# A decoder layer on eight cores: GpSimd's long instructions cut into pieces, new orders for four engines, and the last expert added from PSUM

## The chip, the cores and the metric

One Trainium2 chip, eight cores. Each core computes 8 of the 64 sequences of the batch; nothing is exchanged between cores. The metric is the device time in microseconds of the slowest core.

## The reference

A pre-norm decoder layer on x (64 x 128 x 128, float32), with a context of 120 keys for each sequence:

```python
x = x + attn(layernorm(x))               # 16 heads of 8, rotary q and k, ALiBi bias, causal
x = x + cross_attn(layernorm(x), ctx)    # one head of 128, masked by length
x = x + moe(layernorm(x))

def moe(x):                              # router: sigmoid, 2 of 4 groups, 4 of 16 experts
    h = einsum('td,edf->etf', x, gate_w)
    u = einsum('td,edf->etf', x, up_w)
    y = einsum('etf,efd->etd', silu(h) * u, down_w)
    routed = einsum('td,te->td', y, combine)
    return routed + silu(x @ sh_gate_w) * (x @ sh_up_w) @ sh_down_w
```

The shared part has width 256 and is computed as two more experts of width 128 with weight 1. All 16 experts are computed for all rows, and `combine` is zero for those not chosen.

## The kernel before, in words

All engines run at once, each through a queue of steps that is written out by hand as a table: `TENSOR_ORDER`, `VECTOR_ORDER`, `SCALAR_ORDER`, `POOL_ORDER` (GpSimd), lines 76 to 113. A step is a name and a number, `C4.7` is step C4 for sequence 7. The same name in two tables is the two engines' part in it. An engine never overtakes in its own table; between engines semaphores order the work. SyncE issues the loads, the stacks and the output in a fixed order (L337 to L382), GpSimd issues no DMA.

The 8 sequences of a core are 4 quarters of 2 and 2 chunks of 4. The steps:

- A0, N1, A1, AQ, AK, AV, A3, B3, A4, B4 (number: quarter): the first norm, the projections with rotation, and the split of q and k into three bf16 parts. ScalarE makes the first two parts, GpSimd (A4, L424) the third of q and VectorE (A4, L657) the third of k. SyncE then puts each quarter's parts into a "stack" by six DMAs (L346 to L350), each waiting for its parts (the order is q0k0, q0k1, q1k0, q1k1, q0k2, q2k0). FL are fills of the stacks' mask rows.
- S, M, T, V (S, T, V: unit, 4 heads of one sequence, 32 units; M: sequence): scores and their row maxima (L664), the maxima transposed, scores again transposed and exponentiated (L527), the product with V. S.0, S.8, S.16 and S.24 wait for the stack of their quarter (L849).
- U, C1 to C3 (number: sequence): normalisation, output projection, residual. N2, C4 to C7: second norm and cross attention. N3: third norm. The norms' scaling is L612 on VectorE; the power -1/2 for it is L398 on GpSimd.
- W: each gate and up weight is split into a high part (ScalarE) and a low part `raw - high` (GpSimd, L450), a third of the 18 experts at a time, six instructions of 768 columns.
- L3, R, K0 to K3 (number: chunk): x transposed and split, router logits, and the choice of experts on VectorE (L721 to L763; `comb` at the end).
- E (number: 18 x chunk + place): six matmuls of 512 columns (L969 to L971), tanh on ScalarE (L567), two operations on VectorE (L768 and L774) that give the gated product.
- F (same numbering): four 128-column down matmuls (L982), ScalarE scales them by `comb` in four slices (L583), or copies the two shared experts unscaled in one instruction (L585), into one of two buffers (`qr`, `kr`), and GpSimd adds 512 columns to the running sum `x2` (L474). SyncE stores a chunk when its 18 sums are done (L381).
- KW: warming matmuls on ones, so many as the number says; they fill waits of TensorE.

Chunk 0's experts begin while chunk 1 is still in attention; chunk 1's experts run alone at the end. From the 19th expert on two sets of PSUM banks are used in turn. The places are mapped to experts by `EXPERT_ORDER`; a shared expert is first, and the last but one, of each chunk. The sum of expert i waits for the sum of expert i-1, and the scaling of expert i for the sum of i-2.

Of the kernel before, what the change touches and what calls it, by code (L numbers as in the profile page):

```python
# [68 lines left out]
THIRDS = 3  # L69

def steps(table):
# [9 lines left out]
    C5.2 S.27 T.16 KW.2 C4.3 KW.1 T.17 C5.3 C6.2 S.28 V.16 C7.2 C6.3 T.18 V.17 C7.3 KW.1 V.18 S.29 T.19 KW.4 S.30 V.19 KW.2 L3.0 C1.4 S.31 KW.1 T.20
    M.6 R.0 T.21 C2.4 E.0 V.20 T.22 C3.4 T.23 V.21 E.1 F.0 V.22 V.23 T.24 E.2 T.25 M.7 C1.5 F.1 T.26 E.3 C2.5 V.24 F.2 C3.5 E.4 F.3 V.25 V.26 T.27 E.5
    T.28 C4.4 F.4 V.27 C4.5 E.6 F.5 C5.4 T.29 V.28 E.7 T.30 F.6 T.31 V.29 E.8 F.7 V.30 V.31 C5.5 E.9 C6.4 C6.5 F.8 C7.4 C7.5 E.10 C1.6 F.9 C1.7 E.11
    C2.6 C2.7 F.10 C3.6 C3.7 E.12 F.11 E.13 C4.6 C4.7 F.12 C5.6 C5.7 E.14 C6.6 F.13 C6.7 C7.6 C7.7 E.15 F.14 E.16 L3.1 F.15 E.17 R.1 F.16 E.18 F.17
# [7 lines left out]
    S.19 S.20 C5.1 C7.0 S.21 C1.2 S.22 N3.0 C7.1 S.23 C3.2 M.4 C1.3 S.24 N2.2 N3.1 S.25 C3.3 S.26 M.5 C5.2 N2.3 S.27 C5.3 S.28 C7.2 C7.3 S.29 N3.2
    N3.3 S.30 C1.4 L3.0 S.31 M.6 K0.0 K1.0 E.0 K2.0 E.1 K3.0 E.2 M.7 C1.5 C3.4 E.3 C3.5 E.4 N2.4 N2.5 E.5 E.6 C5.4 E.7 E.8 C5.5 E.9 C7.4 C7.5 E.10
    C1.6 N3.4 C1.7 N3.5 E.11 C3.6 C3.7 E.12 N2.6 N2.7 E.13 C5.6 C5.7 E.14 C7.6 C7.7 E.15 N3.6 N3.7 E.16 L3.1 E.17 K0.1 K1.1 E.18 K2.1 E.19 E.20 K3.1
    E.21 E.22 E.23 E.24 E.25 E.26 E.27 E.28 E.29 E.30 E.31 E.32 E.33 E.34 E.35
# [3 lines left out]
    FL.0 A1.0 A1.1 A3.0 B3.0 A4.0 AV.0 B4.0 FL.1 A1.2 B3.1 FL.4 FL.5 VW.0 AV.1 A3.1 B4.1 VW.1 A3.2 A4.1 A1.3 FL.8 FL.9 B3.2 M.0 A4.2 T.0 T.1 A3.3 T.2  # L99
# [972 lines left out]
```

## Time and profile before

| | us |
|---|---|
| median of 3 runs | 189.68 |
| lowest, highest | 189.41, 191.09 |
| the profiled execution, its own time | 190.65 |
| its span, slowest core (5) | 188.6 |
| spans of the other cores | 185.1 to 187.6 |

The span reaches from the first to the last instruction of a core; 2.05 us of the profiled execution's time lie around it. All rows are of core 5. PE is TensorE (PEld its weight loads), DVE VectorE, ACT ScalarE, POOL GpSimd, SPq the queue of SyncE. A matmul on float32 operands stands as two instructions.

### The profile page before, as it was taken

Reading aid. Unit: us, or ns where it says so; the run is one execution under the profiler, and the core shown is the slowest. Engines: PE = TensorE matmul, PEld = TensorE weight load, DVE = VectorE, ACT = ScalarE, POOL = GpSimd, SP = SyncE. Lnnn points to the kernel's source line nnn. Section 1 sums busy time; section 2 is a strip of 40 time slices with the busy share of each in tenths; the row PEclk is TensorE's granted clock in tenths of the full one; section 3 lists DMA queues with packets and bytes.
Section 4 is the critical chain, followed back from the end, with each engine's and each line's share of the span. In section 5 each row is a group of like instructions: output and inputs, shape, how many; then the busy total and the mean of one; then the engine's idle time right before and its main releaser. Section 6 shows DMA issues by size and latency. Waiting matters only on the chain.

```text
span 188.6 us, 3978 instructions; the slowest of 8 cores (185.1 to 188.6 us)
## 1 busy us (share of the span) xinstructions
PE 167.2 (89%) x1365; PEld 135.0 (72%) x1365; DVE 136.7 (72%) x349; ACT 118.3 (63%) x303; POOL 99.6 (53%) x139
## 2 busy tenths in 40 slices
...
GB/s 120 181 134 117 124 130 244 145 176 181 50 120 235 2 7 0 1 4 0 2 5 0 0 3 2 0 0 0 3 0 56 2 0 0 3 0 2 3 0 57
DMA packets 10732, 9.95 MB, mean 53 GB/s; under 512 B 1792, under 2 KB 10304, under 8 KB 10304
## 3 DMA queue, kind: packets, MB, share of 16 engines
...
q10 hardware_dynamic: 424, 0.36, 0.6%
q8 instruction: 11, 0.18, 0.4%
...
HBM read 5.99 MB, written 0.52 MB: 35 GB/s over the span
## 4 chain that ended last, share of the span: by engine, by line
PE 43%; DVE 23%; POOL 8%; DMA 7%; ACT 7%; issue 7%; SPq 2%; POOLq 1%; ACTq 1%; DVEq 0%
PE pY L982 8%; DMA stacks<-split 5%; PE pV L982 4%; POOL xw L474 3%; PE pV L899 3%; POOL rstd L398 3%; DMA xl<-x_dram 2%; PE pH L969 2%; DVE x L612 2%; PE pX L779 2%; DVE th L768 2%; PE pH L971 2%; PE pH L970 2%; PE pU L971 2%; PE pU L969 2%
## 5 line engine op out<-in xcount | busy, mean ns | idle before, releaser
L474 POOL TENSOR_TENSOR xw<-qr,xw 128x512 f32<-128x512 f32 x18 | 23.0, 1277 | 22.7 <-ACT qr L585 14.7
L474 POOL TENSOR_TENSOR xw<-kr,xw 128x512 f32<-128x512 f32 x18 | 23.1, 1283 | 21.4 <-ACT kr L583 20.9
L768 DVE SCALAR_TENSOR_TENSOR th<-th,pH 128x512 f32<-128x512 f32 x27 | 18.4, 682 | 15.8 <-ACT th L567 15.6
L982 PE MATMUL pY<-w_d,xn1T 128*128 128x128 f32 x216 | 28.7, 276 | 0.0
L982 PEld LDWEIGHTS pY<-w_d,xn1T 128*128 128x128 f32 x216 | 27.1, 191 | 1.3 <-issue 0.2
L664 DVE TENSOR_REDUCE mx<-pS 128x4 f32<-128x512 f32 x32 | 21.9, 683 | 5.9 <-PE pS L856 5.6
L527 ACT ACTIVATE PT<-pT 128x512 f32<-128x512 f32 x32 | 19.0, 595 | 11.0 <-PE pT L885 10.8
L567 ACT ACTIVATE th<-pH 128x512 f32<-128x512 f32 x27 | 16.3, 605 | 8.4 <-PE pH L971 7.9
L774 DVE SCALAR_TENSOR_TENSOR xn1T<-th,pU 128x512 f32<-128x512 f32 x27 | 18.5, 687 | 1.9 <-PE pY L982 1.1
L583 ACT ACTIVATE qr<-pY,comb 128x128 f32<-128x128 f32 x56 | 16.1, 375 | 3.5 <-PE pY L982 2.6
L885 PE MATMUL pT<-stacks 120*128 120x128 bf16 x128 | 15.9, 225 | 0.4 <-ACT PT L527 0.4
L856 PE MATMUL pS<-stacks 120*128 120x128 bf16 x128 | 12.8, 224 | 3.1 <-DMA stacks<-split 1.8
L398 POOL TENSOR_TENSOR rstd<-mv,mhalf 128x1 f32<-128x1 f32 (+1 forms) x20 | 12.5, 623 | 4.5 <-DVE mv L607 2.9
L786 PE MATMUL pV<-ones_r 128*128 128x256 f32 (+1 forms) x51 | 13.0, 383 | 1.0 <-POOL mone L388 1.0
L583 ACT ACTIVATE kr<-pV,comb 128x128 f32<-128x128 f32 x36 | 10.3, 371 | 5.4 <-PE pV L982 3.0
L969 PE MATMUL pH<-x3h,gate_l 128*128 128x512 f32 x27 | 13.0, 483 | 0.7 <-DVE th L768 0.6
L856 PEld LDWEIGHTS pS<-stacks 120*128 120x128 bf16 x128 | 8.0, 99 | 7.3 <-DVE mx L664 3.9
L583 ACT ACTIVATE kr<-pY,comb 128x128 f32<-128x128 f32 x36 | 10.3, 372 | 4.3 <-PE pY L982 1.8
L885 PEld LDWEIGHTS pT<-stacks 120*128 120x128 bf16 x128 | 10.8, 101 | 2.2 <-issue 1.5
L899 PE MATMUL pV<-PT,Vs 128*9 128x128 f32 x256 | 12.3, 279 | 0.0
...
L982 PEld LDWEIGHTS pV<-w_d,xn1T 128*128 128x128 f32 x72 | 10.1, 205 | 1.5 <-DVE xn1T L774 0.7
...
## 6 DMA issues: line engine op xcount, KB each, us to landing
...
```

The source lines that it names most:

```text
L398: pool.tensor_tensor(dst, var, mhalf[:, 0:var.shape[1]], ALU.pow).then_inc(signal, 1)
L474: pool.tensor_tensor(so_far, yw[i % 2], so_far, ALU.add).then_inc(s.acc_ok, 1)
L527: act.activation(PT[:, i % 2, :], pT[:, :], ACT.Exp).then_inc(s.p_ok, 1)
L583: last = act.activation(yw[i % 2][:, q, :], bank[:, q * SEQ:(q + 1) * SEQ], ACT.Copy, scale=comb[:, m, q, e:e + 1])
L664: dve.reduce_max(mx[:, b % 2, u * HU:(u + 1) * HU], pS[:, :].rearrange("p (j k) -> p j k", j=HU), AX.X).then_inc(s.mx_ok, 1)
L768: dve.scalar_tensor_tensor(act_a[:, i % 2, :], th[:, i % 2, :], 1.0, H_BANK[SECOND[i]][:, :], ALU.add, ALU.mult).then_inc(s.a_ok, 1)
L774: dve.scalar_tensor_tensor(gb[:, i % 2, :], act_a[:, i % 2, :], 0.5, U_BANK[SECOND[i]][:, :], ALU.mult, ALU.mult).then_inc(s.g_ok, 1)
L856: last = pe.matmul(pS[:, j * SEQ:(j + 1) * SEQ], Qs[b // QB][0:ROWS, h, seq], Ks[b // QB][0:ROWS, h, seq], start=True, stop=True)
L885: last = pe.matmul(cols, Ks[b // QB][0:ROWS, h, seq], Qs[b // QB][0:ROWS, h, seq], start=b >= BY_CHOICE, stop=True)
L899: last = pe.matmul(pV[j * TILE:j * TILE + VC, u * SEQ:(u + 1) * SEQ], Vs[:, b // NB, b % NB, u * HU + j, :], PT[:, i % 2, j * SEQ:(j + 1) ...
L969: pe.matmul(bank, lo[:, e, :], x3h[:, m], start=True, stop=False)
L982: last = pe.matmul(Y_BANK[SECOND[i]][:, q * SEQ:(q + 1) * SEQ], gb[:, i % 2, q * SEQ:(q + 1) * SEQ], w_d[:, e, :], start=True, stop=True)
```

## The change

1. The low parts (W) are made in eighteen pieces of 256 columns instead of six of 768.
2. GpSimd's sum of an expert is made in two halves of 256 columns (two sequences each). A half waits for the same half of the expert before. ScalarE waits for both halves where it waited for the sum.
3. `EXPERT_ORDER` ends with the second shared expert instead of expert 15, so the last of a chunk has no scale.
4. The last expert of chunk 1 is not copied by ScalarE and added by GpSimd: VectorE adds it straight from PSUM, in two halves. SyncE stores the first half of chunk 1 and ScalarE's queue the second.
5. All four tables are new.

```diff
-EXPERT_ORDER = [EXPERTS, *range(EXPERTS - 1), EXPERTS + 1, EXPERTS - 1]
+EXPERT_ORDER = [EXPERTS, *range(EXPERTS), EXPERTS + 1]
+PIECES = 3
@@ SyncE, behind the loads @@
-            for m in range(CHUNKS):
-                sp.wait_ge(s.acc_ok, (m + 1) * ALL_E)
-                sp.dma_start(out_c[m], x2[:, m * NB:(m + 1) * NB, :]).then_inc(s.out_ok, 16)
-            sp.wait_ge(s.out_ok, 16 * CHUNKS)
+            sp.wait_ge(s.acc_ok, 2 * ALL_E)
+            sp.dma_start(out_c[0], x2[:, 0:NB, :]).then_inc(s.out_ok, 16)
+            sp.wait_ge(s.last_ok, 1)
+            sp.dma_start(out_c[1][:, 0:QB], x2[:, NB:NB + QB, :]).then_inc(s.out_ok, 16)
+            sp.wait_ge(s.out_ok, 16 * (CHUNKS + 1))
@@ GpSimd, step W @@
-                    pool.wait_ge(s.high_ok, i + 1)
-                    pool.tensor_tensor(lo[:, third(i), :], raw[:, third(i), :], hi[:, third(i), :].bitcast(F32), ALU.subtract).then_inc(s.low_ok, 1)
+                    w, p = divmod(i, PIECES)
+                    size = ALL_E // THIRDS // PIECES
+                    piece = slice(third(w).start + p * size, third(w).start + (p + 1) * size)
+                    pool.wait_ge(s.high_ok, w + 1)
+                    pool.tensor_tensor(lo[:, piece, :], raw[:, piece, :], hi[:, piece, :].bitcast(F32), ALU.subtract).then_inc(s.low_ok, 1)
@@ GpSimd, step F @@
-                        pool.wait_ge(s.acc_ok, i)
...
-                    so_far = x2[:, m * NB:(m + 1) * NB, :]
-                    pool.tensor_tensor(so_far, yw[i % 2], so_far, ALU.add).then_inc(s.acc_ok, 1)
+                    e, p = divmod(i, 2)
+                    m, place = divmod(e, ALL_E)
...
+                        pool.wait_ge(s.acc_ok, 2 * (e - 1) + p + 1)
+                    so_far = x2[:, m * NB + p * QB:m * NB + (p + 1) * QB, :]
+                    pool.tensor_tensor(so_far, yw[e % 2][:, p * QB:(p + 1) * QB], so_far, ALU.add).then_inc(s.acc_ok, 1)
@@ ScalarE, step F @@
-                        act.wait_ge(s.acc_ok, i - 1)
+                        act.wait_ge(s.acc_ok, 2 * (i - 1))
@@ ScalarE, behind its last step @@
+            act.wait_ge(s.last_ok, 2)
+            act.dma_start(out_c[1][:, QB:NB], x2[:, NB + QB:2 * NB, :]).then_inc(s.out_ok, 16)
@@ VectorE, step F (F.35 alone) @@
+                if step == "F":
+                    dve.wait_ge(s.y_ps, i + 1)
+                    for p in range(2):
+                        dve.wait_ge(s.acc_ok, 2 * (i - 1) + p + 1)
+                        half_of = x2[:, i // ALL_E * NB + p * QB:i // ALL_E * NB + (p + 1) * QB, :]
+                        y = Y_BANK[SECOND[i]][:, p * QW:(p + 1) * QW].rearrange("p (b d) -> p b d", b=QB)
+                        dve.tensor_tensor(half_of, y, half_of, ALU.add).then_inc(s.last_ok, 1)
@@ TensorE, step E, i == 0 @@
-                        pe.wait_ge(s.low_ok, 2 * THIRDS)
+                        pe.wait_ge(s.low_ok, 2 * THIRDS * PIECES)
```

Of the tables, the stretches that the prediction speaks of, before (-) and after (+); F of GpSimd now counts halves, W pieces:

```diff
 VectorE, start and first quarters
-    A0.0 A0.1 N1.0 FL.2 N1.1 FL.3 AQ.0 AK.0
+    A0.0 N1.0 A0.1 FL.2 FL.3 N1.1 AQ.0 AK.0
-    S.8 A4.2 M.1 S.9 AK.3 S.10 C1.0 S.11 FL.11 S.12
+    S.8 M.1 S.9 AQ.3 S.10 C1.0 S.11 A4.2 S.12
 TensorE, around the third quarter's first scores
-    S.15 T.9 V.8 C2.1 S.16 C4.0 T.10 C3.1 V.9 M.3 S.17
+    T.9 S.15 V.8 C2.1 T.10 C3.1 C4.0 S.16 V.9 M.3 T.11
 TensorE, from chunk 0's last norm to its experts, and chunk 1's norms
-    F.11 E.13 C4.6 C4.7 F.12 C5.6 C5.7 E.14
+    C4.6 F.11 C5.6 E.13 C4.7 F.12 C6.6 C5.7 E.14
 TensorE, around chunk 1's routing
-    R.1 F.16 E.18 F.17 E.19 E.20 F.18 E.21 F.19 F.20
+    R.1 F.16 E.18 E.19 F.17 E.20 F.18 F.19 E.21 E.22
 TensorE, end
-    F.30 E.33 F.31 F.32 E.34 F.33 E.35 F.34 F.35
+    F.30 E.32 F.31 E.33 E.34 F.32 F.33 E.35 F.34 F.35
 ScalarE, end
-    F.31 F.32 E.34 E.35 F.33 F.34 F.35
+    E.33 E.34 F.32 F.33 E.35 F.34
 GpSimd, second and third norms and lows of chunk 0
-    N2.0 M.3 MK.3 MK.4 N2.1 XW.0 XW.1 W.0 C6.0 A4.3 C6.1 N3.0 M.4 W.1 N3.1 M.5 N2.2 W.2 N2.3 XW.2 W.3 C6.2 C6.3 M.6 XW.3 N3.2 N3.3 W.4 W.5 M.7 F.0 F.1
+    N2.0 A3.3 M.3 N2.1 C6.0 W.3 W.4 XW.0 W.5 XW.1 N3.0 C6.1 M.4 A4.3 N3.1 W.6 W.7 W.8 N2.2 N2.3 M.5 XW.2 XW.3 W.9 W.10 W.11 C6.2 C6.3 N3.2 N3.3 M.6 W.12 W.13 W.14 W.15 W.16 W.17 F.0 F.1 M.7
 GpSimd, last norms of chunk 1
-    N2.6 F.9 N2.7 F.10 F.11 XW.6 C6.6 C6.7 XW.7 F.12 F.13 N3.6 N3.7 F.14
+    N2.6 N2.7 XW.6 F.20 XW.7 F.21 F.22 C6.6 F.23 F.24 F.25 C6.7 N3.6 F.26 N3.7 F.27
```

The KW steps hold 62 warming matmuls before and 59 after. VectorE's order around the two routings is the same in both.

## Rows read from the trace of the kernel before

**Rows 1.** Head of the page.

```profile
span 188.6 us, 3978 instructions; the slowest of 8 cores (185.1 to 188.6 us)
```

**Rows 2.** Page, part 1: busy us, share of the span, instructions.

```profile
PE 167.2 (89%) x1365; PEld 135.0 (72%) x1365; DVE 136.7 (72%) x349; ACT 118.3 (63%) x303; POOL 99.6 (53%) x139
```

**Rows 3.** Timeline, TensorE: start, us, instruction [idle before <- releaser].

```profile
45.62 0.40 PE L856 MATMUL pS<-stacks 120*128 120x128 bf16 x4 [1.81 <-DMA stacks<-split]
...
73.38 0.66 PE L779 MATMUL pY<-q_sb,x 128*128 128x128 f32 x4 [1.07 <-DVE x L612]
...
121.45 0.33 PE L779 MATMUL pX<-q_sb,xn 128*128 128x128 f32 x1 [1.24 <-DVE xn L612]
131.84 0.66 PE L779 MATMUL pX<-q_sb,x 128*128 128x128 f32 x4 [1.55 <-DVE x L612]
...
144.73 0.52 PE L969 MATMUL pS<-x3h,gate_l 128*128 128x512 f32 x1 [1.84 <-DVE th L768]
...
182.13 1.16 PE L982 MATMUL pV<-w_d,xn1T 128*128 128x128 f32 x8 [0.55 <-DVE xn1T L774]
```

**Rows 4.** Timeline, VectorE: operations that took long.

```profile
57.07 1.26 DVE L612 TENSOR_SCALAR x<-xw,mv,rstd 128x128 f32<-128x128 f32 x1
...
71.50 1.82 DVE L612 TENSOR_SCALAR x<-xw,mv,rstd 128x128 f32<-128x128 f32 x1 [0.16 <-POOL rstd L398]
...
85.65 1.12 DVE L763 SCALAR_TENSOR_TENSOR comb<-score,trec 128x64 f32<-128x64 f32 x1
...
120.12 1.28 DVE L612 TENSOR_SCALAR xn<-x,mv,rstd 128x128 f32<-128x128 f32 x1 [0.76 <-POOL rstd L398]
...
137.49 1.15 DVE L728 TENSOR_TENSOR top_a<-choice 128x32 f32<-128x32 f32 x1
...
141.28 1.35 DVE L742 TENSOR_TENSOR geq<-geq,late_sb 128x64 f32<-128x64 f32 x1
```

**Rows 5.** Timeline, GpSimd: what ran beside two of them.

```profile
71.43 3.58 POOL L450 TENSOR_TENSOR up_l<-up_raw,up_h 128x768 fp32r<-128x768 f32 x2
...
120.05 1.26 POOL L474 TENSOR_TENSOR xw<-qr,xw 128x512 f32<-128x512 f32 x1
```

**Rows 6.** Groups by line and form: count | busy us, mean ns | idle before.

```profile
L429 POOL TENSOR_TENSOR xl<-xl,rows_sb 128x256 f32<-128x256 f32 x4 | 2.9, 725 | 0.0
...
L768 DVE SCALAR_TENSOR_TENSOR th<-th,pH 128x512 f32<-128x512 f32 x27 | 18.4, 682 | 15.8 <-ACT th L567 15.6
L612 DVE TENSOR_SCALAR x<-xw,mv,rstd 128x128 f32<-128x128 f32 x8 | 6.2, 776 | 1.1 <-POOL rstd L398 1.1
...
L612 DVE TENSOR_SCALAR xn<-xl,mv,rstd 128x128 f32<-128x128 f32 x8 | 2.4, 338 | 0.9 <-POOL rstd L398 0.9
...
L644 DVE TENSOR_TENSOR kr<-pY,k_sb 128x256 f32<-128x256 f32 x4 | 1.7, 414 | 0.0
```

**Rows 7.** Timeline, all engines, the end.

```profile
178.24 1.05 PE L982 MATMUL pV<-w_d,xn1T 128*128 128x128 f32 x8
...
183.15 1.26 POOL L474 TENSOR_TENSOR xw<-qr,xw 128x512 f32<-128x512 f32 x1
183.32 1.14 ACT L583 ACTIVATE kr<-pV,comb 128x128 f32<-128x128 f32 x4 [1.12 <-PE pV L982]
184.55 1.26 POOL L474 TENSOR_TENSOR xw<-kr,xw 128x512 f32<-128x512 f32 x1
185.84 0.39 SPq L381 DMA_DIRECT2D out_dram<-xw  x1
```

**Rows 8.** Timeline, SyncE: the six issues of quarter 3's stack.

```profile
28.79 9.71 SPq L350 DMA_DIRECT2D stacks<-split  x6
```

**Rows 9.** Timeline, VectorE: A4.2 and S.11.

```profile
33.68 0.57 DVE L657 TENSOR_TENSOR split<-kr,split 128x256 bf16<-128x256 f32 x1
...
37.32 0.69 DVE L664 TENSOR_REDUCE mx<-pS 128x4 f32<-128x512 f32 x1
```

**Rows 10.** Windows: us, busy PE PEld DVE ACT POOL, PEclk, DMA share, GB/s.

```profile
46.00:48.00 2.00, 2.00 (x21) 1.36 (x19) 1.50 (x4) 0.60 (x1) 0.00 (x0) 0.52 0.14 44
```

More of the change, by code:

```diff
@@ L81 @@
[L81 to L84, printed above, removed]
@@ new lines @@
+    T.15 S.21 V.14 C7.1 V.15 C2.2 S.22 KW.2 C1.3 M.4 S.23 C3.2 C2.3 KW.3 C3.3 KW.8 S.24 C4.2 KW.2 C4.3 M.5 C5.2 C5.3 S.25 T.16 KW.1 C6.2 KW.2 S.26
+    C6.3 T.17 C7.2 C7.3 V.16 T.18 S.27 V.17 KW.3 T.19 V.18 S.28 V.19 L3.0 S.29 M.6 C1.4 T.20 S.30 R.0 T.21 E.0 T.22 V.20 V.21 V.22 C2.4 T.23 E.1 F.0
+    V.23 T.24 C3.4 S.31 E.2 C1.5 T.25 F.1 E.3 M.7 C2.5 F.2 C3.5 T.26 E.4 V.24 V.25 F.3 T.27 E.5 F.4 T.28 V.26 V.27 C4.4 C4.5 E.6 F.5 T.29 C5.4 C5.5
+    E.7 F.6 V.28 T.30 C6.4 C6.5 E.8 F.7 V.29 V.30 C7.4 E.9 F.8 T.31 C1.6 C7.5 E.10 V.31 F.9 C1.7 C2.6 E.11 F.10 C2.7 C3.6 C3.7 E.12 C4.6 F.11 C5.6
@@ L92 @@
[L92 to L95, printed above, removed]
+    A0.0 N1.0 A0.1 FL.2 FL.3 N1.1 AQ.0 AK.0 FL.6 A3.0 A0.2 A0.3 AQ.1 A4.0 N1.2 AK.1 N1.3 FL.7 FL.10 FL.11 A3.1 AK.2 AQ.2 S.0 S.1 A4.1 S.2 S.3 A3.2 S.4
@@ new lines @@
+    M.0 S.5 S.6 S.7 AK.3 S.8 M.1 S.9 AQ.3 S.10 C1.0 S.11 A4.2 S.12 M.2 A3.3 S.13 C3.0 S.14 C1.1 S.15 N2.0 C3.1 S.16 M.3 C5.0 S.17 N2.1 A4.3 S.18 C5.1
+    S.19 C7.0 S.20 C1.2 N3.0 S.21 C7.1 S.22 C1.3 M.4 N3.1 C3.2 C3.3 S.23 N2.2 N2.3 S.24 C5.2 C5.3 S.25 M.5 S.26 C7.2 C7.3 S.27 N3.2 N3.3 S.28 S.29
+    C1.4 L3.0 S.30 M.6 K0.0 K1.0 E.0 K2.0 E.1 K3.0 E.2 S.31 C1.5 E.3 M.7 C3.4 C3.5 E.4 N2.4 N2.5 E.5 E.6 C5.4 C5.5 E.7 E.8 C7.4 E.9 C7.5 C1.6 E.10
+    C1.7 N3.4 N3.5 E.11 C3.6 C3.7 N2.6 E.12 N2.7 C5.6 E.13 C5.7 E.14 C7.6 C7.7 E.15 N3.6 N3.7 E.16 L3.1 E.17 K0.1 K1.1 E.18 K2.1 E.19 E.20 K3.1 E.21
@@ L96 @@
+    E.22 E.23 E.24 E.25 E.26 E.27 E.28 E.29 E.30 E.31 E.32 E.33 E.34 E.35 F.35
 """)
 SCALAR_ORDER = steps("""
[L99 to L101 removed]
@@ L113 @@
+    W.16 W.17 F.0 F.1 M.7 F.2 F.3 XB.3 XW.4 N2.4 XW.5 MK.5 N2.5 MK.6 F.4 F.5 F.6 F.7 MK.7 F.8 F.9 C6.4 F.10 F.11 F.12 C6.5 N3.4 F.13 F.14 F.15 N3.5
+    F.16 F.17 F.18 F.19 N2.6 N2.7 XW.6 F.20 XW.7 F.21 F.22 C6.6 F.23 F.24 F.25 C6.7 N3.6 F.26 N3.7 F.27 F.28 F.29 F.30 F.31 F.32 F.33 F.34 F.35 F.36
+    F.37 F.38 F.39 F.40 F.41 F.42 F.43 F.44 F.45 F.46 F.47 F.48 F.49 F.50 F.51 F.52 F.53 F.54 F.55 F.56 F.57 F.58 F.59 F.60 F.61 F.62 F.63 F.64 F.65
+    F.66 F.67 F.68 F.69
 """)
```

39 lines of the change are left out of this document (17 added, 22 removed).

## The prediction

> **What bounds the kernel now.** I read the page's head with the spans of the cores first, then its busy line, then the idle times of TensorE in order of time, and then, for each idle time, what VectorE and GpSimd did in it.
>
> The time is that of the slowest core, and the cores lie within 3.5 us of each other [rows 1]. TensorE is busy 89% of the span [rows 2], but that includes warming matmuls that only fill idle time (62 in the order's KW steps). From the first expert matmul on (about 76 us) the queue of TensorE is nearly solid: it holds 36 experts at about 2.27 us each (six 512-column matmuls, four down matmuls), and what it stands still there is added to the end one for one. Ahead of that point the kernel is a chain of short steps that hop between TensorE, VectorE, ScalarE and GpSimd, with VectorE the fullest.
>
> The idle times that matter are few [rows 3]: 1.81 us before the first score matmul of the third quarter (a DMA), 1.07 before the first expert's transposes, 1.24 and 1.55 in the second chunk's norms, 1.84 at its routing, 0.55 at the end. The other cores show the same ones (the four long ones after 60 us within 0.2 us), and the DMA one at anything from nothing to 1.8; the one at the end on some only.
>
> Behind all but the DMA one and the last stands the same picture. A small VectorE operation that takes 0.34 us when alone (the scaling by mean and deviation, L612, 338 ns over eight) [rows 6] takes 1.26, 1.82 and 1.28 us ahead of them (1.28 once more at 130.51), and two tiny router operations (L728, L742) take 1.15 and 1.35 [rows 4]. Each began while GpSimd was inside a long tensor_tensor and ended about 0.09 us after it: 120.12 + 1.28 = 121.40 against 120.05 + 1.26 = 121.31, and 71.50 + 1.82 = 73.32 against the end of the first of two pieces, 71.43 + 1.79 = 73.22 [rows 4, 5]. So VectorE waits for one GpSimd instruction to end, and not for the second one queued behind it. The excess is 8 x (776 - 338) = 3.5 us in the eight scalings of the third norm alone [rows 6], and about 1 us in each of L728, L742 and L763 [rows 4]: over 6.5 us, mostly on the path.
>
> **The lows in eighteen pieces, the sums in halves.** A GpSimd instruction of 768 columns takes 1.79 us, one of 512 takes 1.26 [rows 5]; one of 256 takes 0.725 (L429, nearest in form) [rows 6]. VectorE can therefore be held for at most some 0.73 + 0.09 where it was held up to 1.79 + 0.09 or 1.26 + 0.09: 1.1 us less at a low, 0.5 to 0.6 less at a sum. GpSimd itself pays 18 x 0.725 - 6 x 1.79 = 2.3 us more for the lows, and 2 x 0.725 - 1.26 = 0.19 per expert. For the sums I cost that at nothing: GpSimd needs 1.45 per expert against TensorE's 2.27, and a half waits only for the same half of the expert before, so the 0.13 us between two chained sums (183.15 + 1.26 to 184.55) [rows 7] goes. If the cover were gone it would be 0.19 x 35 = 6.7 us. The lows end at about 75.0 now (71.43 + 3.58 [rows 5]), and the first expert matmul waits for all of them; with six pieces behind the last norm of the first chunk, instead of two long ones, this takes 6 x 0.725 = 4.35 instead of 3.58. As the path beside it gets faster, I charge 0.3 us here (ends 0 and 1.5).
>
> **The orders.** Read against the idle times, place by place:
> - Third norm of sequence 3, before the router (N3.3): was held 1.48 us too long. Now a copy for the row maxima (M.6) stands between GpSimd's last power and the pieces, and a piece is short. Gain 1.2 (ends 0.4 and 1.5).
> - N2.1 and N3.0, around 50 and 57 us: held behind the 1.8 us lows (1.26 - 0.34 = 0.92 at 57.07 [rows 4]; at 50 I take 0.8, the nearest row). Behind N2.1 GpSimd now has a power that waits for ScalarE, behind N3.0 another. Gain 1.7 together (ends 0 and 2).
> - The combine weights (L763, 1.12 instead of 0.23 [rows 4]): one half instead of a whole sum; 0.4 (ends 0 and 0.6).
> - N2.7: TensorE now puts C4.7 behind E.13 instead of beside C4.6, so 1.4 us of matmuls cover the wait, and GpSimd has a short addition of 128 columns behind the power. I take the whole idle time, 1.2 (ends 0.6 and 1.24).
> - N3.7: half a sum stands between the powers of N3.6 and N3.7 and half a sum after, so these come earlier. Gain 1.2 of the 1.55 (ends 0.5 and 1.5).
> - The second routing: L728 and L742 are held 0.6 less each, 1.2 together. Against it, E.21 now stands behind F.19, which needs the product of E.19, not only its first half: one more VectorE operation of 0.69 us. Net 0.5 (ends -0.7 and 1.8).
> - Third quarter's stack. SyncE's six issues begin at 28.79 and end at 38.50 [rows 8]. Its last two wait for the third parts of K and Q. VectorE's A4.2 (L657, at 33.68) is moved from before M.1 to behind S.11 (L664, at 37.32, ends 38.0 [rows 9]), so K's third part is there near 38.4 instead of 34.25, and the fifth issue, which had three others to follow, goes some 2.4 us later, the 1.15 MB of up weights behind it too. TensorE has T.10, C3.1 and C4.0 in front of S.16 now (about 1 us). I charge 0.8 (ends 0 and 3).
> - The start: the first norm no longer waits behind the second load (up to 1 us sooner), but two mask fills now stand before the second norm and hold GpSimd. I take 0 (ends 0.5 lost and 1 gained). On GpSimd the fourth quarter's q2 moves behind M.4, some 3 us later, about as much as its stack had to spare; I take 0 (ends 0 and 1.5 lost).
>
> **The end.** Before: the last down matmuls end at 182.13 + 1.16 = 183.29, ScalarE scales until 184.46, GpSimd adds until 185.81, and the output is issued at 185.84 [rows 3, 7]. After: the shared expert is last and needs no scale, so VectorE adds straight from PSUM. Its nearest row is a PSUM-and-SBUF tensor_tensor of 256 columns, 0.414 us [rows 6]. ScalarE now does the copy F.33 ahead of the tanh E.35: the copy can start when its matmuls end, 178.24 + 1.05 = 179.29, and ends 1.14 later at 180.43 [rows 7]; 0.6 of tanh and 1.4 of VectorE lead to 182.5, so the last down matmuls end at 183.7. Expert 34 is now a scaled one: four slices, 1.14 us, from 181.6 (where TensorE has it) to 182.75; GpSimd's halves of it end at 183.5 and 184.2. VectorE then adds 183.75 to 184.15 and 184.2 to 184.6, and the last issue is at 184.65 instead of 185.84: 1.2 gained (ends 0.6 and 1.8). The output's second half is half as long and has its own queue; I count nothing for that.
>
> The trace shows that a VectorE operation with one operand in PSUM is not held: L768 means 682 ns over 27, with GpSimd adding beside many of them [rows 6]. The Trainium skill, SBUF — State Buffer, section "SBUF: two separate sides", says the port pair is given to one instruction for its whole length, and takes in VectorE operations in a 2-port mode or with two SBUF inputs. By that rule the new final add, with one input in PSUM, runs beside GpSimd's second half and the issue is at 184.65; if it did take the pair, its first half would wait until 184.2 and the issue would be near 185.0. The trace agrees with the rule.
>
> **The sum.** Gains of the places ahead of the end: 1.2 + 1.7 + 0.4 + 1.2 + 1.2 + 0.5 = 6.2; charges 0.3 + 0.8 = 1.1; so 5.1. Where a wait goes, the next release is seldom far behind (all queues were reordered, and each place is priced alone), so I take two thirds, 3.3. With the end's 1.2 that is 4.5 us. The profiled execution took 190.65 (span 188.6, 2.05 around it), so it would be 186.15; it stood 0.97 above the median of the runs, 189.68, and against that the forecast is 185.2 us.
>
> **The rivals.**
> 1. Every held VectorE operation on the path is freed, the whole 6.2 without discount or charges, and the end's 1.2 besides with 0.7 more back from the shorter idle time (after the stop behind the DMA this core's clock is granted at 0.52 [rows 10], 1.2 instead of 2.4 GHz, and shorter stops spare it that). About 8 in all at most, 7 as a value: 182.7. For it: no queue past 76 us has another limit. Against: GpSimd's pieces are more in number, so more VectorE operations meet one. Chance 0.14.
> 2. The holds only change place: twice as many GpSimd instructions, as much GpSimd time or more, so the path meets as many of them, and the new orders' own waits eat the rest. Then only the end remains: 189.68 - 1.2 = 188.5. For it: the profile's hold is set by whichever instruction is running, and GpSimd's work grows by 2.3 + 6.7 = 9 us. Against: both the rows' lengths and the places speak of shorter holds. Chance 0.18.
> 3. The slower side: the late third part of K. From the point where the stack of quarter 3 lands later than about 46.6 (45.6 now, plus 1 of cover), TensorE stands still over 2 us on every core, and after such a stop its clock is granted at half: 0.52 in the stretch behind the stop on this core [rows 10]. Price: issue 2.4 later, less 1.0 of cover, plus 1.7 of half clock (3.4 us at half rate) on cores that had none, is 3.1; the same at the fourth quarter, whose q2 comes later by about its slack: 0.2 and another 1.7 of clock, 1.9. Together 5.0 against the 4.5 gained: 190.2. Chance 0.09.
>
> **How the numbers follow.** Forecast 0.59, rivals 0.14, 0.18 and 0.09. The forecast's own range is 183.6 to 187.3. The whole range is 182.6 to 189.0: it holds the forecast, most of rivals 1 and 2, and leaves out rival 3. A measurement of this kernel tells about 1% from no change, here 1.9 us, so the bound is 187.8. Faster by over 1%: the forecast, rival 1, and a few hundredths of rival 2, 0.76. Within 1%: most of rival 2 and a tail of the forecast, 0.16. Slower: rival 3 without its mild half, 0.08.
>
> **What would show it.** In the profile of the changed kernel: eighteen L-rows of lows near 0.7 us and about 70 halves near 0.7; L612, L728 and L742 never over about 0.8; TensorE without the 1.24 and 1.55 us waits, with the routing one at 1.5 to 2; the first expert's transposes waiting under 0.4; the last output issued 1.2 us after the last down matmul or less, where it is 2.55 now. Wrong would be: a score matmul of the third or fourth quarter waiting over 2 us for its stack; the first expert matmul waiting for a low; VectorE held as long in total as before; or GpSimd's sums trailing so that ScalarE's copies wait for them in the solid part.

## The result, and the profile after

The changed kernel takes **183.27 us** (median of 4 runs, 182.17 to 183.29) beside 189.55 us for the kernel before on the same chip (4 runs, 188.41 to 191.09): a ratio of 0.9663, 95% interval 0.9615 to 0.9712. That is 6.3 us less where 4.5 were forecast; it lies in the stated range, 1.9 us under the forecast and near the value of rival 1 (182.7). Single cores differ in the clock that TensorE is granted, and both kernels have cores that keep 2.4 GHz from S.0 to their last down matmuls: the span of such a core is 185.1 us in before (core 1) and 178.7 to 178.9 in the changed kernel (cores 6 and 1), 6.2 to 6.4 less. So the gain is not one of the clock.

The page of the changed kernel, slowest core (2), its head and busy line [rows 1, 2]:

```profile
span 181.4 us, 4054 instructions; the slowest of 8 cores (178.7 to 181.4 us)
PE 165.7 (91%) x1362; PEld 135.3 (75%) x1362; DVE 132.1 (73%) x351; ACT 117.5 (65%) x302; POOL 106.9 (59%) x185
```

GpSimd has 46 instructions and 7.3 us of work more than before, VectorE two instructions more and yet 4.6 us less. Where VectorE's time went is in the groups of instructions by line and form, core 2 (columns: busy us, mean ns; idle before). They answer to [rows 6] and [rows 4, 5]; L612 is now L620, L728 is L736, L742 is L750, L763 is L771, L450 is L454, L474 is L479, L713 is L721, L768 is L776:

```profile
L620 DVE TENSOR_SCALAR x<-xw,mv,rstd 128x128 f32<-128x128 f32 x8 | 4.6, 585 | 0.3 <-POOL rstd L400 0.2
L736 DVE TENSOR_TENSOR top_a<-choice 128x32 f32<-128x32 f32 x2 | 0.4, 193 | 0.1
L750 DVE TENSOR_TENSOR geq<-geq,late_sb 128x64 f32<-128x64 f32 x2 | 0.4, 224 | 0.1
L771 DVE SCALAR_TENSOR_TENSOR comb<-score,trec 128x64 f32<-128x64 f32 x2 | 0.4, 224 | 0.1
L721 DVE TENSOR_TENSOR x3l<-xn,x3h 128x512 fp32r<-128x512 f32 x2 | 1.7, 856 | 0.6 <-ACT xn L484 0.6
L454 POOL TENSOR_TENSOR up_l<-up_raw,up_h 128x256 fp32r<-128x256 f32 x9 | 6.7, 771 | 0.0
L454 POOL TENSOR_TENSOR gate_l<-gate_raw,gate_h 128x256 fp32r<-128x256 f32 x9 | 6.6, 753 | 0.0
L479 POOL TENSOR_TENSOR xw<-kr,xw 128x256 f32<-128x256 f32 x34 | 24.3, 733 | 13.9 <-ACT kr L588 13.4 <-ACT kr L590 0.5
```

Three things are to be seen. The scalings of the third norm fell from 776 to 585 ns on average. The three router operations stand at their bare length. One operation, the split of x (L721), rose from 692 to 856: it now meets the row of low pieces. The idle times of TensorE on core 2, in order of time, beside [rows 3]:

```profile
59.66 0.38 PE L873 MATMUL pS<-stacks 120*128 120x128 bf16 x4 [1.18 <-DVE mx L672]
...
68.95 0.66 PE L796 MATMUL pY<-q_sb,x 128*128 128x128 f32 x4 [0.36 <-DVE x L620]
...
72.74 0.50 PE L986 MATMUL pH<-x3h,gate_l 128*128 128x512 f32 x1 [0.52 <-POOL up_l L454]
...
139.07 1.33 PE L999 MATMUL pV<-w_d,xn1T 128*128 128x128 f32 x8 [1.98 <-DVE xn1T L782]
...
176.95 1.16 PE L999 MATMUL pV<-w_d,xn1T 128*128 128x128 f32 x8 [1.03 <-DVE xn1T L782]
```

The wait ahead of the first expert's transposes is 0.36 (1.07 before), the two of chunk 1's norms are 0.43 and 0.18 (1.24 and 1.55 before), none waits for a stack. Four are new or longer: 1.18 ahead of S.24, where VectorE takes S.23's maximum behind C3.2 and C3.3; 0.52 at the first expert, which waits for a low; 1.98 at the second routing (1.84 before); 1.03 ahead of the last down product (0.55 before). The end, timeline of core 2, beside [rows 7]:

```profile
177.18 1.40 POOL L479 TENSOR_TENSOR xw<-qr,xw 128x256 f32<-128x256 f32 x2 [0.38 <-ACT qr L588]
178.15 0.90 DVE L791 TENSOR_TENSOR xw<-pV,xw 128x256 f32<-128x256 f32 x2 [1.25 <-PE pV L999]
178.60 0.39 SPq L383 DMA_DIRECT2D out_dram<-xw  x1
179.07 0.41 ACTq L594 DMA_DIRECT2D out_dram<-xw  x1
```

The last issue comes 0.96 us after the last down matmuls end (176.95 + 1.16 = 178.11), where it was 2.55.

To place the differences, here are the moments at which TensorE starts certain steps, from each trace, the median of the eight cores, as differences. Between E.12, L3.1's transposes, E.26 and F.35 TensorE has the same steps in both tables. Between S.0 and E.12 the old orders have A1.3 and eight warming matmuls more; in the new ones A1.3 stands ahead of S.0, which starts at 22.6 us instead of 22.1. X0 (L3.0's transposes) and E.0 are less comparable, as the new orders put two scores behind X0:

| kernel | S.0 to X0 | X0 to E.0 | S.0 to E.12 | E.12 to L3.1 | L3.1 to E.26 | E.26 to F.35 | F.35 to end | span |
|---|---|---|---|---|---|---|---|---|
| before | 50.4 | 3.0 | 93.0 | 15.8 | 25.2 | 24.4 | 6.45 | 186.95 |
| after | 45.1 | 3.8 | 89.1 | 13.5 | 25.1 | 24.8 | 4.43 | 179.45 |
| e1 old orders, all cut | 47.2 | 3.8 | 89.8 | 15.0 | 24.9 | 24.4 | 6.59 | 183.1 |
| e2 new orders, whole sums | 45.5 | 3.8 | 89.3 | 15.2 | 24.8 | 24.8 | 4.79 | 181.6 |
| e3 new orders, whole lows | 48.2 | 3.6 | 91.9 | 13.6 | 24.6 | 24.8 | 4.42 | 182.2 |
| e4 old orders, new end | 49.1 | 3.0 | 91.8 | 15.8 | 25.5 | 24.4 | 5.56 | 185.25 |
| e5 after, old end | 45.2 | 3.8 | 89.1 | 13.5 | 25.0 | 24.8 | 6.05 | 180.9 |
| e6 orders alone | 49.0 | 3.1 | 92.0 | 15.2 | 24.6 | 24.8 | 5.88 | 185.15 |
| e7 36 pieces of lows | 44.8 | 4.9 | 91.0 | 13.6 | 25.7 | 24.8 | 4.41 | 181.95 |
| e8 F.19 and E.35 moved | 45.0 | 3.8 | 88.9 | 13.6 | 24.6 | 24.3 | 5.16 | 179.15 |
| e9 last third whole | 45.0 | 3.7 | 88.8 | 13.5 | 25.1 | 26.0 | 4.52 | 180.9 |
| e10 S.23 earlier | 45.5 | 3.8 | 89.4 | 13.5 | 25.6 | 26.2 | 4.67 | 182.2 |
| e11 e9, e10 and F.19 | 46.3 | 3.7 | 90.1 | 13.5 | 24.6 | 25.2 | 4.62 | 180.9 |
| e12 F.19 moved | 45.0 | 3.8 | 88.9 | 13.6 | 24.6 | 24.8 | 4.39 | 179.1 |

One column mixes two values. In L3.1 to E.26 a core of the changed kernel takes either 24.6 us, with its clock at 2.4 GHz throughout (cores 0, 1, 4, 6), or 25.7, with a stretch at 1.2 GHz behind the routing stop of 1.98 us (cores 2, 3, 5, 7); the 25.1 of the table is between them. In before it is 25.0 to 25.2 on six cores and 25.9 on two. S.0 to E.12 is mixed in the same way: 88.9 to 89.1 on seven cores of the changed kernel, 90.3 on core 2, which falls to 1.2 GHz behind 61 us as well.

The profiled execution of before is about 1 us above that kernel's usual one (median span of the cores 186.0 over its compared runs), since the DMA stop ahead of S.16 (0 to 1.8 us by core and run) fell on most cores; e4, with the same orders, shows 1.3 us less up to E.12. On the chip of e9, e10 and e11 one die ran at a lower clock in most executions of every kernel, before's too, so for these three the stages ahead of the experts and the spans of the other die are read, not the times.

### The profile page after: what moved, and what is told of

It reads as the page before. It is cut to its first block, busy times and chain, and to the rows that moved or that the text cites. A ratio compares the mean times of both kernels' runs of the same rounds, so it can differ in the third digit from the quotient of the medians.

```text
span 181.4 us, 4054 instructions; the slowest of 8 cores (178.7 to 181.4 us)
## 1 busy us (share of the span) xinstructions
PE 165.7 (91%) x1362; PEld 135.3 (75%) x1362; DVE 132.1 (73%) x351; ACT 117.5 (65%) x302; POOL 106.9 (59%) x185
## 4 chain that ended last, share of the span: by engine, by line
PE 35%; issue 27%; POOL 16%; DVE 14%; ACT 3%; DMA 2%; POOLq 1%; DVEq 0%; ACTq 0%
POOL xw L479 8%; PE pY L999 5%; PE pS L873 4%; PE pV L916 4%; PE pX L796 4%; PE pT L902 3%; POOL rstd L400 3%; POOL up_l L454 3%; DVE xn L620 2%; DMA xl<-x_dram 2%; PE pT L901 2%; DVE stats L609 2%; DVE mx L672 2%; POOL mv L398 2%; PE pH L986 2%
## 5 line engine op out<-in xcount | busy, mean ns | idle before, releaser
L479 POOL TENSOR_TENSOR xw<-qr,xw 128x256 f32<-128x256 f32 x36 | 25.7, 732 | 20.5 <-ACT qr L590 10.7
L479 POOL TENSOR_TENSOR xw<-kr,xw 128x256 f32<-128x256 f32 x34 | 24.3, 733 | 13.9 <-ACT kr L588 13.4
L776 DVE SCALAR_TENSOR_TENSOR th<-th,pH 128x512 f32<-128x512 f32 x27 | 18.4, 683 | 15.2 <-ACT th L572 14.8
L588 ACT ACTIVATE qr<-pY,comb 128x128 f32<-128x128 f32 x64 | 18.2, 370 | 5.9 <-PE pY L999 3.6
L572 ACT ACTIVATE th<-pH 128x512 f32<-128x512 f32 x27 | 16.4, 606 | 6.6 <-PE pH L988 6.2
L398 POOL TENSOR_SCALAR mv<-mv 128x1 f32<-128x1 f32 (+1 forms) x19 | 5.2, 276 | 14.8 <-DVE mv L612 14.8
L999 PE MATMUL pV<-w_d,xn1T 128*128 128x128 f32 x72 | 9.9, 281 | 3.0 <-DVE xn1T L782 3.0
L776 DVE SCALAR_TENSOR_TENSOR th<-th,pS 128x512 f32<-128x512 f32 x9 | 6.2, 685 | 7.9 <-ACT th L572 7.8
```

What stands on the lines that cost most here:

```text
L479: pool.tensor_tensor(so_far, yw[e % 2][:, p * QB:(p + 1) * QB], so_far, ALU.add).then_inc(s.acc_ok, 1)
L588: last = act.activation(yw[i % 2][:, q, :], bank[:, q * SEQ:(q + 1) * SEQ], ACT.Copy, scale=comb[:, m, q, e:e + 1])
L776: dve.scalar_tensor_tensor(act_a[:, i % 2, :], th[:, i % 2, :], 1.0, H_BANK[SECOND[i]][:, :], ALU.add, ALU.mult).then_inc(s.a_ok, 1)
L999: last = pe.matmul(Y_BANK[SECOND[i]][:, q * SEQ:(q + 1) * SEQ], gb[:, i % 2, q * SEQ:(q + 1) * SEQ], w_d[:, e, :], start=True, stop=True)
```

## The experiments

**Two theories stood at the start.** A: GpSimd's shorter instructions shorten VectorE's holds, and that is the gain. B: the new orders bring it, and cutting alone does not.

**e1: the old orders, with the cut.** GpSimd's old table with each W written as three and each F as two; the rest as before.

```diff
+PIECES = 3
-    W.0
+    W.0 W.1 W.2
-    F.0 F.1
+    F.0 F.1 F.2 F.3
```

> The kernel before with its own four orders, its own expert order and its own end; only GpSimd's lows are made in eighteen pieces and its sums in halves, each piece in the place of the whole. Theory A (shorter GpSimd instructions shorten the holds of VectorE): 1.1 us less at each of three lows on the path, 0.6 less at each of some five sums, of which about 3 to 4 us reach the end: 185.5 to 187. Theory B (the new orders bring the gain ahead of the end, the cutting alone does not): under 1 us, 188.7 to 190. In both, the end keeps its 6.4 us from the last down matmuls to the end of the span.

Measured: 187.53 us beside 190.3, ratio 0.9889 (0.9775 to 1.0002); the median span of the cores 183.1. The time lies between the two bands, 0.5 us above A's and 1.2 below B's, and the stages speak for A as well: the stretches up to E.12 and E.12 to F.35 are 3.2 and 1.1 us shorter than before's, though the first is only 1.9 shorter than e4's. Cutting alone gives some 2 to 3 us; the interval of the ratio just takes in no change. In its trace (core 0) the router's L734 still takes 396 ns on average (193 bare, 670 before) and the waits of chunk 1's norms are 0.81 and 1.14, between before and after.

**e2 and e3: the new orders, with one of the two cuts undone.** In e2 each pair of halves is one sum again, in e3 PIECES is 1 and W stands where its first piece stood.

```diff
 e2
-                    e, p = divmod(i, 2)
+                    e = i
 e3
-PIECES = 3
+PIECES = 1
```

> The changed kernel, but GpSimd adds each expert in one instruction of 512 columns, in the place of its first half; lows in eighteen pieces, orders and end as changed. Theory A: the holds of about 1.28 us come back in the second chunk's norms and routing, some three or four of 0.5 us on the path: 184.8 to 186. Theory B: the orders keep GpSimd's sums away from VectorE's short operations even when whole: 183 to 184.

> The changed kernel, but the lows in six instructions of 768 columns, each in the place of its first piece. Theory A: holds of up to 1.8 us come back at the second and third norms of the first chunk, 1 us each at two or three places: 184.5 to 186. Theory B: 183 to 184. Against both, the six pieces at the end of the lows take 4.6 us where two whole ones take 3.6, and the first expert waited 0.52 us for the last of them, so up to 0.5 us could come back.

Measured: e2 184.29, ratio 0.9736 (0.9626 to 0.9846); e3 186.07, ratio 0.9828 (0.9702 to 0.9953). Neither theory's band fits either time: e2 lies between the two bands, e3 just above A's (186) and far above B's (184), so B fails there. The stages are sharper than the times. Whole sums cost exactly the stretch of chunk 1's norms, 15.2 instead of 13.5, with waits of 0.98 and 1.34 instead of 0.43 and 0.18, and 0.36 at the end. Whole lows cost 3.1 us up to X0 and nothing after E.12. Each cut pays where its instructions run.

**e4: the old orders with the new end.** The new expert order, F.35 by VectorE out of PSUM, the output in two transfers.

```diff
-EXPERT_ORDER = [EXPERTS, *range(EXPERTS - 1), EXPERTS + 1, EXPERTS - 1]
+EXPERT_ORDER = [EXPERTS, *range(EXPERTS), EXPERTS + 1]
 ScalarE, GpSimd
-    F.35
 VectorE
+    F.35
```

> The kernel before, its orders and whole instructions, with the new end alone: the shared expert last, VectorE adds it from PSUM in two halves, the output of the second chunk in two DMAs on two queues. From the last down matmuls' start to the end of the span it took 6.46 us before and 4.38 in the changed kernel (core 1 of each), so 2.1 us less if the end is worth the same here: 187.4 to 188. If the gain at the end came from the orders around it, under 1 us: 188.7 to 189.3.

Measured: 188.97, ratio 0.9963 (0.9911 to 1.0014). From F.35 to the end it takes 5.56 us instead of 6.45, 0.9 less, and the time lies in the second band. What the last addition waits for, 2.45 us on core 0, is GpSimd's whole sum of the expert before it.

**e5: the change with the old end alone.**

```diff
 ScalarE
+    F.35
 GpSimd
+    F.70 F.71
 VectorE
-    F.35
```

> The changed kernel with the old way to end alone: ScalarE copies the last expert out of PSUM, GpSimd adds it in two halves, one output transfer. If the new end is worth what the stages of the two kernels show (last expert's issue to the end of the span 6.45 before, 4.43 after): 2.0 us over the changed kernel, 185.0 to 185.6 us. If it is worth the 1.2 us of the forecast: 184.3 to 184.7. If, as with the old orders, it is worth 0.9 (e4) and the rest of the 2.0 comes from the expert order or the halves: 184.0 to 184.4.

Measured: 184.47, ratio 0.9748 (0.9707 to 0.9790). Against the change: 1.2 us by the times, 1.45 by the spans, 1.6 by the ratios. F.35 to the end is 6.05 us, 0.4 under before: the last copy is unscaled now and takes 0.60 instead of 1.14 us. So of the 2.0 us that the end shows, 1.6 are the new way to end, addition from PSUM in halves and split output together, and 0.4 the order of experts, which loses them again with the longer stop ahead of F.35 (1.03 for 0.55).

**e6: the new orders alone**, whole lows, whole sums, the old end.

```diff
-PIECES = 3
+PIECES = 1
-                    e, p = divmod(i, 2)
+                    e = i
 ScalarE, GpSimd
+    F.35
 VectorE
-    F.35
```

> Only the new orders of the engines and the new expert order: lows in six, whole sums, the old end. Theory A (the shorter GpSimd instructions carry the gain, the orders next to nothing): 188.5 to 190. Theory B (the orders carry it): 185 to 186, the new end lacking. Theory C, by the runs so far, in which each part has a share (orders about 2.9 us before the experts, cutting the lows 2.8, cutting the sums 1.3, end 2.0): 187 to 188.5.

Measured: 188.81, ratio 0.9953 (0.9919 to 0.9986). A's band holds it and B falls: the orders without the cut are worth 0.9 us. What stands ahead of the first expert's transposes, core 0 (timeline), and VectorE's groups there by form:

```profile
70.39 1.95 DVE L617 TENSOR_SCALAR x<-xw,mv,rstd 128x128 f32<-128x128 f32 x1 [0.19 <-POOL rstd L399]
70.46 3.57 POOL L453 TENSOR_TENSOR up_l<-up_raw,up_h 128x768 fp32r<-128x768 f32 x2
72.39 0.66 PE L785 MATMUL pY<-q_sb,x 128*128 128x128 f32 x4 [1.45 <-DVE x L617]
```

```profile
L617 DVE TENSOR_SCALAR x<-xw,mv,rstd 128x128 f32<-128x128 f32 x8 | 7.1, 903 | 1.0 <-POOL rstd L399 1.0
L733 DVE TENSOR_TENSOR top_a<-choice 128x32 f32<-128x32 f32 x2 | 0.4, 193 | 0.1
```

The new orders free the router (193 ns, 670 before) but hold the scalings longer than before's (903 ns on average, 776 before), and the stop ahead of the first expert's transposes grows from 1.07 to 1.45. With short pieces at the same places it is 0.36. The orders and the cut are not two gains side by side: the orders take away the slack between an operation and the next low, which is good only if the low is short. Alone they are worth 0.9 us and about 2.1 (e1), together 4.8 to 5.1 (e5); the excess of some 2 us stands against e1's interval of 1.1% each way, so its size is not settled. The stages show less. From S.0 to E.12, against e4 (the old orders without a stop for the stack), the cut gives 2.0, the orders -0.2, both 2.7; from E.12 to L3.1 it is 0.9, 0.6 and 2.3. And a part of the first excess is clock: six of e6's eight cores have a stretch at 1.2 GHz behind 62 us and take 92.0 to 92.3 for S.0 to E.12, the two without it 91.0. Among cores at 2.4 GHz (e4 91.5, e1 89.8, e6 91.0, changed kernel 88.9) the excess there is 0.4 us. So some 0.4 us of it lie ahead of E.12 and 0.8 in the norms of chunk 1.

**e7: each piece of the lows cut once more.**

```diff
-PIECES = 3
+PIECES = 6
-    W.0 W.1 W.2
+    W.0 W.1 W.2 W.3 W.4 W.5
```

> The changed kernel with each piece of the lows cut once more, 36 pieces of 0.4 us or so, at the same places of GpSimd's order. If it is the length of a single GpSimd instruction that VectorE pays for, holds of up to 0.95 us go to about 0.5 and the experts begin 0.3 to 0.8 us earlier: 182.4 to 183.0. If three pieces were already shorter than VectorE's slack, only the cost of 18 more instructions is left (0.06 us each by the fixed part of the two sizes) and the first expert waits longer for its low: 183.3 to 184.2.

Measured: 184.78, ratio 0.9740 (0.9700 to 0.9780), 1.5 us slower than the change and beyond both bands. The hold went on shrinking, 0.3 us up to X0. The rest is the other side of the trade (groups of core 0; then core 7's timeline and its windows of 3 us with busy time by engine and PEclk, the granted clock):

```profile
L455 POOL TENSOR_TENSOR gate_l<-gate_raw,gate_h 128x128 fp32r<-128x128 f32 x18 | 8.4, 497 | 0.0
```

```profile
73.05 0.56 PE L987 MATMUL pH<-x3h,gate_l 128*128 128x512 f32 x1 [1.63 <-POOL up_l L455]
```

```profile
73.00:76.00 3.00, 2.95 (x10) 2.01 (x10) 2.05 (x11) 0.60 (x1) 0.00 (x0) 0.56 0.01 3
...
142.00:145.00 3.00, 3.00 (x9) 2.32 (x9) 2.72 (x20) 1.03 (x3) 0.00 (x0) 0.50 0.00 0
```

Half the columns cost 497 ns on average, not half of 753 (medians 458 and 726); the expectation had put the cost of one more cut at 0.06 us, and it is 0.18. Twelve pieces now stand between the last power and the first expert: X0 to E.0 rises from 3.8 to 4.9, TensorE stops 1.63 us, and on core 7 the clock behind the stop is granted at 0.56 (1.2 GHz for most of the stretch) and again at 0.50 behind the routing stop. I had not counted the clock. The two prices can be told apart: on the three cores that keep 2.4 GHz up to E.12 (0, 3, 5) the stretch from S.0 takes 89.7 to 89.8 us for 88.9 in the change, so 0.9 is the net price of the pieces alone. The other five take 91.0 to 91.8. Behind the routing stop all eight cores fall to 1.2 GHz, four in the change, and each pays 1.1 us (25.7 for 24.6).

**e8: F.19 behind E.21 on TensorE, and E.35's tanh ahead of F.33 on ScalarE.**

```diff
 TensorE
-    F.18 F.19 E.21 E.22
+    F.18 E.21 F.19 E.22
 ScalarE
-    F.32 F.33 E.35 F.34
+    F.32 E.35 F.33 F.34
```

> The changed kernel with two steps moved. TensorE takes the 20th expert's down product (F.19) behind E.21 instead of ahead of it: the stop of 1.98 us at 139.07 goes to about 1.3, and the stage from E.17 to E.22 is 0.5 to 0.7 us shorter. ScalarE takes the last tanh (E.35) ahead of the copy F.33: the stop of 1.03 us ahead of the last down product goes to about 0.6. Together 0.9 to 1.1 us faster than the changed kernel, 182.2 to 182.6. If instead the wait for routing only moves to E.21's successor and the copy F.33 then holds the last sums, 183.0 to 183.8.

Measured: 182.71, ratio 0.9631 (0.9593 to 0.9669). The time lies between the two bands. L3.1 to E.26 is 0.4 us shorter in the median, and F.35 starts 0.5 earlier after E.26, but the end grows from 4.43 to 5.16. The timeline of core 0 says why:

```profile
174.01 1.16 PE L1001 MATMUL pV<-w_d,xn1T 128*128 128x128 f32 x8 [0.55 <-DVE xn1T L784]
174.99 1.40 POOL L481 TENSOR_TENSOR xw<-qr,xw 128x256 f32<-128x256 f32 x2
175.81 0.42 DVE L793 TENSOR_TENSOR xw<-pV,xw 128x256 f32<-128x256 f32 x1 [1.86 <-POOL xw L481]
```

The stop ahead of F.35 fell from 1.03 to 0.55, and the last addition now waits for GpSimd's half of expert 34, because the copies F.33 and F.34 that feed it went behind the tanh. The early tanh only moves the wait. What F.19's place does is taken up at e12.

**e9, e10, e11: two more repairs, and all together.** e9 makes the last third of up's lows (W.15 to W.17) in one instruction; e10 takes S.23's maximum between C3.2 and C3.3 on VectorE; e11 is both with F.19 moved.

```diff
 e9
+                    if w == 2 * THIRDS - 1:
+                        piece = third(w)
 e10
-    C3.2 C3.3 S.23
+    C3.2 S.23 C3.3
```

> The changed kernel with the last third of up's lows computed in one instruction of about 1.8 us in place of the last three pieces of 0.76 us; the other five thirds stay in pieces. If the first expert's stop (0.52 us) and the stretch from the first transposes of normalised rows to the first expert (3.8 us, 3.0 before) come from the fixed part of eighteen instructions: that stretch goes to 3.3 to 3.5 and the time to 182.7 to 183.0. If the longer hold on VectorE's L721 (1.02 us now) gives it back: the stretch stays at 3.7 to 3.9 and the time at 183.2 to 183.5.

> The changed kernel with VectorE's maximum of S.23 ahead of C3.3 instead of behind it. The stop of 1.18 us ahead of S.24 goes to 0.3 to 0.6. If TensorE is the bound of this stretch, X0 comes 0.3 to 0.7 us earlier (182.6 to 183.0); if VectorE's own chain (C3.3, N2.3, then C5.3) bounds it, the stop only moves behind S.24 and the time stays at 183.1 to 183.5.

> The changed kernel with F.19 moved behind E.21 on TensorE (worth 0.6 us of the way to the last down product in e8), the last third of the lows whole and S.23's maximum earlier; the tanh stays where the change put it, since in e8 its gain of 0.5 us was taken back by a last addition that waited for GpSimd. If the three add up: 181.6 to 182.3. If the first two alone hold: 182.1 to 182.6. If only F.19's place counts: 182.6 to 182.9.

Measured: e9 185.18, e10 186.36 and e11 185.18 us beside 192.0 for before (ratio of e11 0.9631, 0.9556 to 0.9706). In the median spans of the other die's cores (before 186.3) they stand at 179.45, 180.5 and 180.55; e8's, on its chip, at 179.3 beside 186.2. The changed kernel's own median span, on its chip, is 179.6. Neither repair gave anything: e9 is level with the change, e10 0.9 us behind it, and all together (e11) are where e10 is. e9, core 0 (timeline):

```profile
71.10 0.47 PE L988 MATMUL pH<-x3h,gate_l 128*128 128x512 f32 x1 [0.43 <-DVE x3l L723]
```

The wait for the low has become a wait for the split x3l, held by the long low (X0 to E.0 3.7 for 3.8): the second band of its expectation. e10, core 0:

```profile
59.02 0.38 PE L873 MATMUL pS<-stacks 120*128 120x128 bf16 x4 [0.37 <-DVE mx L672]
59.97 0.33 PE L796 MATMUL pX<-q_sb,xn 128*128 128x128 f32 x1 [0.57 <-DVE xn L620]
61.34 0.33 PE L796 MATMUL pX<-q_sb,xn 128*128 128x128 f32 x1 [0.80 <-DVE xn L620]
```

1.18 became 0.37, and two stops of 0.57 and 0.80 stand behind it; X0 comes 0.4 us later after S.0 (45.5 for 45.1). With S.23's maximum first, C3.3's norm statistics come later, GpSimd's power for them too, and VectorE itself stands idle 0.76 us for that power at 60.68. So this place is a chain through VectorE, GpSimd and VectorE again, and the long stop of TensorE was the cheaper place to have the wait.

**e12: F.19 behind E.21, alone.**

```diff
 TensorE
-    F.18 F.19 E.21 E.22
+    F.18 E.21 F.19 E.22
```

> The changed kernel with F.19 behind E.21 on TensorE and nothing else. In e8 and e11 the stretch from E.17 to E.22 fell by 1.3 us and the next, E.22 to E.26, rose by 0.9, so the net is 0.4 to 0.6 us, and the end of the changed kernel stays at 4.4 us. If so: ratio to the kernel before 0.960 to 0.964 (182.0 to 182.7 beside 189.6), the best of all. If the last product's wait for VectorE takes the gain back at the end: 0.966.

Measured: 182.72, ratio 0.9615 (0.9566 to 0.9664), the lowest of all kernels, though its interval overlaps the change's. L3.1 to E.26 is 24.6 in e8 and e12 (25.1 after), F.35 follows E.26 as in the change, and the end stays at 4.39. On core 0 the single stop of 1.99 became two, 1.26 and 0.96, and the sum of the stops is the same (with the change's next one, 0.26, it had 2.25). So for a core at 2.4 GHz the move is worth nothing: 24.6 on all eight cores of e12, and 24.6 on the four cores of the changed kernel that keep that clock. What it gives back is the clock of the other four. The windows (columns as in e7) of three cores of the changed kernel, 0, 2 and 3, in this order, and then of core 0 of e8, whose stop is split as well:

```profile
139.00:142.00 3.00, 3.00 (x17) 2.48 (x16) 2.72 (x20) 0.63 (x2) 0.00 (x0) 1.00 0.00 0
139.00:142.00 3.00, 2.93 (x13) 2.54 (x14) 2.79 (x18) 0.28 (x1) 0.21 (x1) 0.65 0.00 0
139.00:142.00 3.00, 3.00 (x12) 2.46 (x11) 2.41 (x15) 1.39 (x5) 0.00 (x0) 0.73 0.01 3
139.00:142.00 3.00, 2.82 (x19) 2.37 (x18) 2.69 (x20) 0.56 (x2) 0.00 (x0) 1.00 0.00 0
```

In the traces of the eight kernels that have the new orders and one routing stop of 1.8 to 2.0 us (the change, e2, e3, e5, e6, e7, e9, e10), 32 of 64 cores fall to 1.2 GHz behind it and take 1.1 us more from L3.1 to E.26. With the stop split (e8, e11, e12) none of 24 does.

## Why the prediction held, and where it missed

**The mechanism held.** VectorE waits for the one GpSimd instruction that runs, and shorter instructions mean shorter holds: an excess of 3.5 us in the eight scalings became 8 x (585 - 338) = 2.0, the longest of them is 0.87 (1.82 before; "never over about 0.8" was said), and e2 and e3 give each share back at its own place. The halves measured 0.73 and the low pieces 0.72 (median) as priced; the low pieces' mean of 0.75 to 0.78 has a reason of its own, under (4). The waits of 1.24 and 1.55 went to 0.43 and 0.18, the routing's is 1.98 (1.5 to 2 was said), the transposes' 0.36 (under 0.4 was said).

**The step that failed is the discount.** The places ahead of the end summed to 6.2 of gains less 1.1 of charges, 5.1, and I took two thirds, 3.3, because each place was priced alone. e5, the change without its end, is 189.58 - 184.47 = 5.1 us faster than before (by the ratio 4.8). With the end's 1.2 to 1.6 that is 6.0 to 6.7, and 6.3 was measured. The argument behind the discount was that the next release is seldom far behind where a wait goes. Chunk 1's norms show that it was not so here: their waits fell by 2.2 us, and the stretch E.12 to L3.1 by 2.3.

**Term by term**, the undiscounted sum holds in the three stretches, while two charges in it were wrong and cancel in part.

1. From the start to E.12, forecast 1.2 + 1.7 + 0.4 - 0.3 - 0.8 = 2.2. E.12 comes 2.3 us earlier than in e4's trace and 3.5 earlier than in before's, with its DMA stop. (Counted from S.0 it is 2.7 and 3.9, as S.0 itself starts 0.4 to 0.5 later, with A1.3 and five more warming matmuls ahead of it.)
2. E.12 to L3.1, forecast 1.2 + 1.2 = 2.4; measured 2.3 (15.8 to 13.5).
3. Second routing, forecast 0.5; measured 0.6 from L3.1 to E.26 on cores at 2.4 GHz (25.2 to 24.6). The orders alone give 0.7 there (24.5 in e6), since they free L728 and L742. In the medians only 0.1 is left, as four cores fell to 1.2 GHz behind the stop where two did before; the forecast has no term for that. The charge of 0.69 for E.21 behind F.19 is not seen as a price at full clock (e12: the wait is only divided otherwise).
4. The lows at the first expert, charged 0.3; measured 0.8 (X0 to E.0, in e1 as well), with a wait of 0.52 for a low on every core. That was named as a sign of error and it came. The difference of the lengths, 4.35 - 3.58 = 0.77, had been cut to 0.3. Besides, a hold runs the other way: on core 2 the six pieces take from 68.09 to 72.68, and the last of them takes 1.17 us instead of 0.72. It is recorded from 71.52, while VectorE's split x3l (two inputs in SBUF) runs from 71.08 to 72.10, itself held by the piece before it (1.02 us for 0.69). On all eight cores the last piece takes 1.17 to 1.18. So about 0.45 of the 0.52 us, by an estimate from these lengths, is GpSimd held by VectorE.
5. The stop of 1.18 us at S.24 is in no term; e10 shows that another order of VectorE does not remove it.
6. The third quarter's stack, charged 0.8: nothing.

SyncE's six issues, core 3, first in the changed kernel, then in before:

```profile
28.62 11.73 SPq L352 DMA_DIRECT2D stacks<-split  x6
40.40 0.62 SPq L376 DMA_DIRECT2D up_raw<-up_dram  x1
```

```profile
29.64 9.40 SPq L350 DMA_DIRECT2D stacks<-split  x6
39.09 0.77 SPq L374 DMA_DIRECT2D up_raw<-up_dram  x1
```

The issues end 1.3 us later, less than the 2.4 of the forecast as they began 1.0 earlier, and no core waits at S.16. **Rival 3** so lost its trigger: the late third part is there, the stop is not, T.10, C3.1 and C4.0 stand in front of S.16 now. **Rival 2** (only the end remains, 188.5) falls with e1, e3 and e5. **Rival 1** came nearest in value, 182.7, but by luck and not for its own reason: not every hold was freed (585 ns is not 338), the charges came in part, and the clock, from which it hoped for 0.7, still falls on some cores.

**The end** was forecast at 1.2 and is 1.2 to 1.6 (e5). The issue order is as told: VectorE's first half starts at 178.15, its store is issued at 178.60, and GpSimd's second half runs until 178.58. A hold of VectorE until then would put that store near 179.0. The Trainium skill, SBUF — State Buffer, section "SBUF: two separate sides", lets an operation with one PSUM input go beside GpSimd; by that rule the store is at 178.60, and the trace agrees. The smaller last transfers also land sooner: from the last issue to the end of the span 2.29 us on core 0 (177.11 to 179.4), 2.75 in e5 (177.85 to 180.6), for which I had counted nothing.
